# Layer 3 attention: sums of the exponentials taken once for two key steps, the pair added on GpSimd

### What is the reference?

```python
scores = jnp.einsum('bhqd,bhkd->bhqk', Q, K) / scale
causal = jnp.tril(jnp.ones((S, S), dtype=bool))
scores = jnp.where(causal, scores, jnp.float32(-jnp.inf))
attn = jax.nn.softmax(scores, axis=-1)
out = jnp.einsum('bhqk,bhkd->bhqd', attn, V)
...
att = jnp.einsum('bhqd,bkd->bhqk', q, k_shared) * (1.0 / math.sqrt(hd))
att = jnp.where(causal[None, None, :, :], att, -jnp.inf)
att = jax.nn.softmax(att, axis=-1)
y = jnp.einsum('bhqk,bkd->bhqd', att, v_shared)
```

### Which lines change?

GpSimd adds the exponentials of an odd key step onto those of the even step before it, in place, once `weigh` of the even step has read them; TensorE multiplies the sum with the ones, once for both steps (`add_up`), in the odd step after. `expT` has four buffers in layer 3 instead of two. Values and sums are copied out of PSUM separately. Finished heads of the first four quads are kept in a small tensor and in columns of V that are no longer read, instead of in a tensor of their own. VectorE's division comes one step later. Layer 1 computes no separate sums and keeps its order of work.

```diff
-        expT = sb("expT", [P, 2, G, TB])
+        expT = sb("expT", [P, EXPS, G, TB])          # EXPS = 4 if whole else 2
...
-                    for n in range(O_BANKS):
-                        for g in range(G):
-                            stationary = k.ones[:, 0:32] if n == 1 else values(quads[u], g, j)
-                            m = pe.matmul(k.ps[32 * g:32 * g + 32, 4 + n, cols], stationary,
-                                          expT[:, s % 2, g, cols], start=j == 0, stop=j == TPB * (qb + 1) - 1,
-                                          skip_group_check=True)
+                    for g in range(G):
+                        m = pe.matmul(k.ps[32 * g:32 * g + 32, 4, cols], values(quads[u], g, j),
+                                      expT[:, s % EXPS, g, cols], start=j == 0, stop=j == TPB * (qb + 1) - 1,
+                                      skip_group_check=True)
                     m.then_inc(used.sem, 1)
+
+                def add_up(r):
+                    u, qb, j = steps[2 * r]
+                    b, cols = NB * u + qb, span(2 * r)
+                    pe.wait_ge(paired.sem, 2 * r + 2)
+                    if j == 0 and b > 0:
+                        pe.wait_ge(sums_out.sem, b)
+                    for g in range(G):
+                        m = pe.matmul(k.ps[32 * g:32 * g + 32, 5, cols], k.ones[:, 0:32],
+                                      expT[:, 2 * r % EXPS, g, cols], start=j == 0, stop=j == TPB * (qb + 1) - 2,
+                                      skip_group_check=True)
+                    m.then_inc(summed.sem, 1)
...
                     if s > 0:
                         weigh(s - 1)
+                    if whole and s % 2 == 1 and s >= 3:
+                        add_up((s - 3) // 2)
...
-                    if s >= 2:
-                        act.wait_ge(used.sem, s - 1)
+                    if s >= EXPS:
+                        act.wait_ge(used.sem, s - EXPS + 1)
+                        if whole and s % 2 == 0:
+                            act.wait_ge(summed.sem, (s - EXPS) // 2 + 1)
...
             def _(pool):
+                for r in range(NS // 2 if whole else 0):
+                    for pair in range(2):
+                        heads, cols = slice(2 * pair, 2 * pair + 2), span(2 * r + 1)
+                        even = expT[:, 2 * r % EXPS, heads, cols]
+                        pool.wait_ge(exp_done.sem, 2 * (2 * r + 1) + pair + 1)
+                        pool.wait_ge(used.sem, 2 * r + 1)
+                        pool.tensor_tensor(even, even, expT[:, (2 * r + 1) % EXPS, heads, cols], ALU.add)\
+                            .then_inc(paired.sem, 1)
...
-                        if s - 3 - part in last_step:
-                            finish.vector(dve, last_step.index(s - 3 - part), part, o_raw, evacuated)
+                        if s - LATER - part in last_step:        # LATER = 4 if whole else 3
+                            finish.vector(dve, last_step.index(s - LATER - part), part, o_raw, evacuated, sums_out)
...
-        o_kept = sb("o_kept3", [P, C, T])
+        o_first = sb("o_first3", [P, TT, P])
+        def o_kept(u):
+            return o_first if u == 0 else v_all[:, :, (u - 1) * P:u * P]
```

More of the change, by code:

```diff
@@ L693, in attention @@
     O_BANKS = 2 if whole else 1
+    EXPS = 4 if whole else 2
     NBLOCKS = NQ * NB
@@ L740, in attention @@
         scored, exp_done, used = tally("scored"), tally("exp_done"), tally("used")
-        evacuated = tally("evacuated")
+        evacuated, sums_out = tally("evacuated"), tally("sums_out")
+        paired, summed = tally("paired"), tally("summed")
         M_OPS = 4 if whole else 1
@@ L937, in _ @@
                 weigh(NS - 1)
+                if whole:
+                    add_up(NS // 2 - 1)
             @block.scalar
@@ L945, in evacuate, with evacuate_sums @@
                         finish.wait_taken(act, b - 2)
-                    act.activation(o_raw[:, b % 2, :, :], k.ps[:, 4:4 + O_BANKS, :], ACT.Copy)\
-                       .then_inc(evacuated.sem, 1)
+                    act.activation(o_raw[:, b % 2, 0, :], k.ps[:, 4, :], ACT.Copy).then_inc(evacuated.sem, 1)
+                def evacuate_sums(b):
+                    act.wait_ge(summed.sem, (last_step[b] + 1) // 2)
+                    act.activation(o_raw[:, b % 2, 1, :], k.ps[:, 5, :], ACT.Copy).then_inc(sums_out.sem, 1)
                 act.wait_ge(ready.sem, NREADY)
@@ L951, in _ @@
                     act.wait_ge(scored.sem, s + 1)
-                    if s >= 2:
-                        act.wait_ge(used.sem, s - 1)
+                    if s >= EXPS:
+                        act.wait_ge(used.sem, s - EXPS + 1)
+                        if whole and s % 2 == 0:
+                            act.wait_ge(summed.sem, (s - EXPS) // 2 + 1)
                     for pair in range(2):
                         heads = slice(2 * pair, 2 * pair + 2)
-                        act.activation(expT[:, s % 2, heads, span(s)], k.ps[:, heads, span(s)], ACT.Exp,
+                        act.activation(expT[:, s % EXPS, heads, span(s)], k.ps[:, heads, span(s)], ACT.Exp,
                                        scale=scale).then_inc(exp_done.sem, 1)
@@ L959, in _ @@
                         evacuate(last_step.index(s - 1))
+                    if whole and s > 1 and s - 2 in last_step:
+                        evacuate_sums(last_step.index(s - 2))
                 evacuate(NBLOCKS - 1)
+                if whole:
+                    evacuate_sums(NBLOCKS - 1)
             @block.gpsimd
             def _(pool):
+                for r in range(NS // 2 if whole else 0):
[6 more added lines that the diff above has]
+                            .then_inc(paired.sem, 1)
                 finish.gpsimd(pool, o_raw, evacuated, NBLOCKS)
@@ L996, in take @@
                     dve.memset(free_note[:, 0:1], 0.0).then_inc(max_emptied.sem, 1)
+                LATER = 4 if whole else 3
                 dve.memset(kf[:, :, :], 1.0).then_inc(ready.sem, 1)
@@ L1011, in _ @@
                     for part in range(finish.PARTS):
-                        if s - 3 - part in last_step:
-                            finish.vector(dve, last_step.index(s - 3 - part), part, o_raw, evacuated)
+                        if s - LATER - part in last_step:
+                            finish.vector(dve, last_step.index(s - LATER - part), part, o_raw, evacuated, sums_out)
                 for part in range(finish.PARTS):
-                    finish.vector(dve, NBLOCKS - 1, part, o_raw, evacuated)
+                    finish.vector(dve, NBLOCKS - 1, part, o_raw, evacuated, sums_out)
 class MoveHeads:
@@ L1045, in gpsimd, with vector @@
             pool.wait_ge(self.moved[n].sem, 16 * 2 * HEADS_AT_ONCE * (blocks // 2))
-    def vector(self, dve, b, part, o_raw, evacuated):
+    def vector(self, dve, b, part, o_raw, evacuated, sums_out):
         if b < NB:
@@ L1088, in vector @@
             if part == 0:
-                dve.wait_ge(evacuated.sem, b + 1)
+                dve.wait_ge(sums_out.sem, b + 1)
                 if b > 0:
@@ L1094, in vector @@
         dve.wait_ge(self.inverted.sem, 2 * b + 2)
+        dve.wait_ge(evacuated.sem, b + 1)
         o = o_raw[:, b % 2, 0, :]
         if u < C:
-            dve.tensor_tensor(self.o_kept[:, u, qb * TB:(qb + 1) * TB], o, self.rec[:, :], ALU.mult)               .then_inc(self.taken.sem, 1)
+            kept = self.o_kept(u)[:, qb * TPB:(qb + 1) * TPB, :]
+            dve.tensor_tensor(kept, o.rearrange("p (a n) -> p a n", n=P), self.rec[:, :].rearrange("p (a n) -> p a n", n=P),
+                              ALU.mult).then_inc(self.taken.sem, 1)
             return
@@ L1118, in layer1 @@
                   MoveHeads(core, o_c, s_c, [(w_out[:, 0, :], io["L1_out_w"]), (b_out[:, :], io["L1_out_b"])]))
-        project_out(core, o_c, w_out, b_out)
+        project_out(core, lambda c, b: o_c[:, c, b * TB:(b + 1) * TB], w_out, b_out)
 def project_out(core, heads_out, weights, bias, result=None):
@@ L1144, in _ @@
                     project(pe, k.ps[:, grp.bank(oc + b % 2 * C), :], lambda c: weights[:, c, oc * P:(oc + 1) * P],
-                            lambda c: heads_out[:, c, b * TB:(b + 1) * TB], chunks).then_inc(k.filled.sem, 1)
+                            lambda c: heads_out(c, b), chunks).then_inc(k.filled.sem, 1)
         @block.vector
@@ L1822, in layer3 @@
                   KeepHeads(core, o_kept, [(w_out[:, :, :], io["L3_wo"]), (b_out[:, :], io["L3_bo"])]))
-        project_out(core, o_kept, w_out, b_out, io["out"])
+        project_out(core, lambda c, b: o_kept(c)[:, b * TPB:(b + 1) * TPB, :], w_out, b_out, io["out"])
 def layer3_blocks(core, ctx, v_all, v_one):
```

### What did one profiled run look like?

One profiled execution on the slowest core, in us unless ns is written; L12 is line 12 of the kernel. 1 busy time (PEld: TensorE's weight loads), 2 busy tenths in 40 slices (PEclk: granted clock), 3 DMA queues, 4 the chain that ended last, 5 costly groups with the idle time before them and its releaser, 6 DMA issues. The chain is left out here.

```text
span 4575.9 us, 51980 instructions
## 1 busy us (share of the span) xinstructions
PE 4068.7 (89%) x20024; PEld 1705.8 (37%) x20024; DVE 2065.5 (45%) x3969; ACT 1324.0 (29%) x1885; POOL 189.6 (4%) x274
## 2 busy tenths in 40 slices
PE   6668999899997997999998559996889999999998
PEld 2223444344443321444457424442223333333333
DVE  7785000121122772222212344444666666776661
ACT  6775000111110452111112111110334444444442
POOL 0000000000000100111100320000000000000000
PEclk8788999999998896999999769997999999999999
DMA  3014000200001202000059741212120210001000
GB/s 107 28 37 168 27 9 0 89 10 14 14 14 23 37 15 80 35 20 15 12 215 354 245 157 61 69 63 77 48 52 20 52 29 23 23 15 28 22 4 37
DMA packets 131193, 268.60 MB, mean 59 GB/s; under 512 B 19541, under 2 KB 62421, under 8 KB 128561
## 3 DMA queue, kind: packets, MB, share of 16 engines
q1 hardware_dynamic: 107312, 216.70, 14.9%
q0 software_dynamic: 12288, 28.21, 2.1%
q10 hardware_dynamic: 11392, 20.98, 1.2%
HBM read 182.11 MB, written 89.06 MB: 59 GB/s over the span
## 5 line engine op out<-in xcount | busy, mean ns | idle before, releaser
L975 DVE TENSOR_REDUCE part_max<-ps 128x1 f32<-128x512 f32 (+2 forms) x1600 | 898.1, 604 | 481.5 <-PE ps L868 475.1
L956 ACT ACTIVATE expT<-ps 128x1024 f32<-128x1024 f32 (+3 forms) x800 | 672.9, 893 | 968.8 <-PE ps L903 822.0
L868 PE MATMUL ps<-kst,qst 128*128 128x512 bf16 (+4 forms) x1600 | 482.0, 363 | 41.7 <-DVE part_max L975 39.4
L897 PE MATMUL ps<-qf,kf 32*128 32x512 f32 (+6 forms) x3200 | 423.1, 599 | 20.6 <-ACT expT L956 10.0
L235 PE MATMUL ps<-xn,wa 128*128 128x512 f32 x768 | 350.1, 617 | 81.3 <-issue 57.5
L235 PE MATMUL ps<-xn,wf 128*128 128x512 f32 x832 | 360.9, 595 | 10.7 <-DVE wf L1315 10.7
L235 PE MATMUL ps<-xn_in,wf 128*128 128x512 f32 (+1 forms) x704 | 306.2, 597 | 24.2 <-DMA xn_in<-xn_saved 21.5
L917 PE MATMUL ps<-expT,ones 128*32 128x512 f32 (+3 forms) x2560 | 293.3, 530 | 0.0
L386 ACT ACTIVATE cand<-bit,table,step 128x264 f32<-128x264 int32 x512 | 259.2, 594 | 58.9 <-DVE bit L421 58.9
L235 PEld LDWEIGHTS ps<-xn,wa 128*128 128x128 f32 x768 | 151.7, 199 | 278.7 <-issue 256.4
L868 PEld LDWEIGHTS ps<-kst,qst 128*128 128x128 bf16 (+1 forms) x1600 | 134.5, 99 | 304.5 <-DVE part_max L975 234.6
(11 more groups left out here) (240 smaller groups left out, 4143.8 us busy)
## 6 DMA issues: line engine op xcount, KB each, us to landing
w_exp<-in_L_we SPq DMA_DIRECT2D x64, 768.0 KB, 5.5
slots_x<-zero SPq DMA_DIRECT2D x4, 4096.0 KB, 29.2
xe<-slots_x SPq DMA_DIRECT2D x64, 256.0 KB, 7.4
slots_y<-ye ACTq DMA_DIRECT2D x64, 256.0 KB, 6.5
qst<-q_p SPq DMA_DIRECT2D x128, 128.0 KB, 3.1
q_p<-halves SPq DMA_DIRECT2D x36, 256.0 KB, 2.7
idx<-in_L_idx SPq DMA_DIRECT2D x68, 132.0 KB, 2.1
wf<-in_L_wq SPq DMA_DIRECT2D x3, 2816.0 KB, 17.4
```

The lines of the kernel that those rows point to most:

```text
L868: pe.matmul(k.ps[:, bank, 0:width], qst[0:K_M, b % 2, g, i * P:(i + 1) * P], kst[0:K_M, keys, 0 if quads[u].shared else g, c * TB:c * TB + ...
L897: m = pe.matmul(k.ps[:, g, cols], kf[at:at + K_S, keys, j * P:(j + 1) * P], qf[at:at + K_S, slot, cols], start=not diagonal, stop=not whol ...
L956: act.activation(expT[:, s % 2, heads, span(s)], k.ps[:, heads, span(s)], ACT.Exp, scale=scale).then_inc(exp_done.sem, 1)
L975: dve.tensor_reduce(part_max[:, b % 2, TPB * g + i, c:c + 1], k.ps[:, bank, 0:width], X_AXIS, ALU.max).then_inc(max_emptied.sem, 1)
```

### How fast was the old version?

| | before |
|---|---|
| median of 3 runs | 4584.69 us |
| profiled execution, own time | 4577.66 us |
| its span | 4575.9 us |
| PE busy, whole span | 4068.7 us (89%) |
| DVE / ACT / POOL busy, whole span | 2065.5 / 1324.0 / 189.6 us |
| layer 3 attention, quads 0 to 3, 3190 to 3886 us | PE 652.89, DVE 463.69, ACT 283.13, POOL 0.00 us busy of 696.00 |
| layer 3 attention, quads 4 to 7, 3886 to 4510 us | PE 602.74, DVE 399.70, ACT 281.66, POOL 0.00 us busy of 624.00 |
| granted TensorE clock in the two stretches | 0.99 and 1.00 |

### What did the forecast say?

TensorE was taken to bound layer 3's attention, busy 1256 of 1320 us; gains of 63 us in full pairs and 15 in narrow steps, less perhaps 8, net 70: 4515 us, 8 in 10 between 4485 and 4552.

### Faster or slower?

About level: a run takes 0.48% more time than it did.

The changed kernel took 4604.89 us (median of 7 runs, 4598.07 to 4610.41) against 4583.07 us for the kernel before, run alongside (7 runs, 4575.56 to 4593.23): a ratio of 1.0048, 95% interval 1.0036 to 1.006. It is slower by half a per cent. The profiled execution took 4598.34 us, its span 4596.6 us; TensorE was busy for 3975.4 us (before 4068.7), VectorE for 2124.5 (2065.5), GpSimd for 807.8 (189.6).

What follows compares the result with a forecast made beforehand.

Steps and rivals of the forecast that it cites:

- What is removed, 129 us: Layer 3 attention, TensorE: odd steps' sum matmuls go; full-width about 100 us, narrower 21 and 8, about 129 us.
- What the round trip and the maxima give back: Layer 3's even steps: a 3.39 us round trip of score and exponentials, or VectorE's maxima at 0.68 us, limits the saving.
- the 90 pairs of full steps: Layer 3 full-width steps with four maxima: each even step can shorten by some 0.7 of 0.88 us, 63 us gained.
- the pairs with narrow steps: Layer 3 narrow steps: VectorE limits, at 0.68 us a maximum and four or five a step; 15 us gained.
- The six full pairs of the last block: Last quad, no maxima left: steps already take the 3.39 us round trip, TensorE waits 0.18 us a step; no gain.
- GpSimd's own time: GpSimd's adds of 1024 columns: 1.7 or 3.4 us each; two have about 6 us before their sum matmul.
- The failed step: GpSimd in layer 3: two adds at 1.7 to 3.4 us each should nearly fit in about 6 us.
- the way to the other side: GpSimd's adds over 4 us each, or maxima slowed from 0.68 to 1 us: about 4610 us; slower given 0.07.

### Why the prediction missed

The change halves the matmuls that sum the exponentials in layer 3 and pays with 320 adds on GpSimd, two for each of 160 pairs of key steps, 2.4 us each at full width. The prediction was 4515 us (4485 to 4552), 70 us faster; measured were 4605 against 4583.

**The main cause.** While GpSimd runs an add, VectorE's instructions that read SBUF alone and work with two operands there (or, for the cast, copy within SBUF) wait for its end. In the changed kernel the x add grew from 693 to 2016 ns, the cast of the maxima's rest from 215 to 717, the subtraction after it from 280 to 706, the products from 683 to about 1100: 61 us of VectorE. VectorE hands out maxima through two PSUM banks only, so TensorE stood still behind it: for 170 us of the stage by the records against 107 in the kernel in which those instructions were taken off VectorE or off SBUF (both traces lack the same 158 matmul records, an estimated 24 us; before the change it was 62). Its clock was at the lower level for 89 us against 7. These 63 us of idle time and some 41 for the clock are about what the kernel lost. Shown by runs: with the adds cut to one column and everything else left, 4506.8 us; with the adds in full but the products and the x add on GpSimd and the maxima's rest in PSUM, 4507.2 us; with TensorE's sums back in full and the adds kept, 4677.1 us, 96 us over the kernel before. The hold-up costs about 98 us and turns a gain of 75 into a loss of 22.

The Trainium skill, SBUF — State Buffer, section "Who interferes with whom", says that a VectorE instruction with both inputs in SBUF contends with a GpSimd instruction that reads SBUF, that copies and casts can contend when they run in a mode with two ports, and that the one that comes first has the shared ports for its whole instruction while the other waits. By that rule the trace agrees: the x add that began 0.62 us into an add ended 0.55 us behind it, and the subtraction that reads PSUM kept its 278 ns. The same section has reductions and instructions with one SBUF input free of it; here the maxima stayed at 682 ns and the reciprocals, one operand in SBUF, at 1742 ns (1743 before).

**What is removed, 129 us: too high.** Of TensorE's work 96 full sets of sum matmuls go, and 64 narrower ones. The prediction priced a full set at 0.88 us by the distance of two starts, but then took 12 of 28 of the group's 234.1 us, which is 1.045 us a set, since busy time counts each set's end that overlaps the next instruction. By 0.88 the 96 sets are 84 us and the whole 113. The stage's sum leaves 104.

**What the round trip and the maxima give back: the total close, by luck in part.** The 70 us of gain were added up from the steps and not from the 129. Without the hold-up the kernel gains 75 us (4581.5 to 4506.8), and the mechanism shows: where no maxima are left, the steps stay 3.39 us apart, with the wait for the exponentials grown from 0.18 to 1.04 us in every other one. But the parts were off, by the distances of the exponentials in the kernel before and in the two without the hold-up (adds cut to one column; instructions moved off VectorE or off SBUF): the 90 pairs of full steps gained 44 to 47 us where the prediction had 63, less perhaps 8; the pairs with narrow steps gained 28 to 32 where it had 15. The errors nearly cancel. The six full pairs of the last block gained nothing (1 us lost), as foreseen.

**GpSimd's own time: right.** It was bounded at 1.7 to 3.4 us an add; it measured 2.4, a pair of full width 4.64 to 5.2 from start to end (most 4.67), inside the 6 us allowed. TensorE waited for a pair once, 0.6 us.

**The failed step** is the one that takes GpSimd's price to be its own length against its deadline ("Two adds have about 6 us ... so either should nearly fit") and leaves VectorE's hold-up out of the sum. It stood there only as the way to the other side, with 4610 us and a chance of 0.07, and with the wrong instructions: the maxima were to grow from 0.68 to 1 us, and they did not grow at all. The groups before list what GpSimd could meet: in a stage of 1320 us there are 31 casts, 31 subtractions, 31 products and 15 x adds between operands in SBUF, 108 in all. With GpSimd busy for 618 of 1355 us, as it turned out, each would meet an add with a chance of 0.46 and wait half of its 2.3 us: an estimate of 108 x 0.46 x 1.15 = 57 us of VectorE, beside the 61 measured. The trace has 54 of the 108 held, by 1.13 us on average, but unevenly: 10 of the 15 x adds by 2.0 us each, 7 of the 31 subtractions. With the prediction's own 1.7 to 3.4 us an add, the same estimate gives 30 to 120 us. So the hold-up could have had a term of its own.

**The clock was not in the sum either.** It went with the long stops: it is down for 89 us in the changed kernel, for 10 with the adds cut to one column and for 7 with the instructions moved. In the stage TensorE stood still for over 1.5 us at a time 28 times in the changed kernel, 3 and 2 times in the other two, and once before; the clock fell 21 times, 3, 2 and 2 times. The score set behind a stop of 2.34 us took 2.09 us instead of 1.14. The Trainium skill, TensorE: Matmul & The Clock Gate, section "A second HAM failure mode: psum-queue depth-cycling", describes small pauses between groups of matmuls, in a kernel that cycles through PSUM banks, that make the clock go to and fro between its two levels. The trace agrees on the to and fro, with its 21 falls, but small pauses alone did little here: with the instructions moved, pauses of 107 us in all, nearly all under 1.5 us each, came with 2 falls.

### What carries over to other kernels?

Before work moves to an idle GpSimd, list what VectorE does at the same time by where its operands lie: reductions, instructions with one operand in SBUF that are no copies, and reads of PSUM ran beside GpSimd at full speed here, while copies within SBUF and operations on two SBUF operands waited for the end of the GpSimd instruction that they met. Either give those few instructions to GpSimd too, or let one operand lie in PSUM (both together: 4605 to 4507 us), or cut GpSimd's work into short instructions (4605 to 4545 us, though it is busy 146 us longer). The first cure worked in full only with both parts: one operand in PSUM alone gave 29 us, the products and the x add moved alone 50, both 95. Price the hold-up on the engine that hands out a scarce buffer, not on the two engines that collide.

### What was not expected of the hardware?

- The hold-up is per instruction, not a share of bandwidth: with GpSimd's instructions of 2.40 us the cast took 717 ns on average, with pieces of 0.75 us 386, with one-column adds 215.
- A 16-partition cast of 128 columns can be held as long as a 128-partition add of 512: the longest of either took 2.4 and 2.7 us.
- It goes both ways: GpSimd's add at 4109.15, begun while a VectorE product ran, took 2.81 us, against a mean of 2.35 once VectorE had no such instruction.
- GpSimd adds two float32 operands of 1024 columns in 2.35 to 2.40 us, 2.3 ns a column; 256 columns take 0.73 to 0.75 us.
- A trace can lack matmul records of one kind only: 158 of 1280 max matmuls here, with all their weight loads on record. The counts of weight loads and matmuls on the page tell.
